# A graph layer's first pass over the matrix: matmuls on fp32 words as they are, in place of matmuls on high and low parts

## What was changed

Both operands of the first pass's matmuls become the loaded tiles themselves, type F32: one matmul for each `b` and `u`, four a tile. The buffers of the parts and the ScalarE and VectorE instructions that fill them go. The load of a node tile waits on TensorE's count of halves (`halves_used`, which begins at 4) in place of the count of parted node tiles (`x_parted`, which began at 2); the load of a matrix tile no longer waits for parts. TensorE waits for the loads themselves.

```diff
--- before.py
+++ after.py
@@ -59,16 +59,6 @@
 
 
 
-        with ExitStack() as first_layer:
-            def over(name, shape, dt=F32R):
-                return first_layer.enter_context(nc.sbuf_tensor(name, shape, dt))
-            over("over_ring_low", [P, 6144], F32)
-            a_parts = [over(f"a_parts{i}", [P, 2, CH]) for i in range(2)]
-            over("over_high0", [P, N - 1024], F32)
-            a_parts.append(over("a_parts2", [P, 2, CH]))
-            over("over_high1", [P, N - 1024], F32)
-            a_parts.append(over("a_parts3", [P, 2, CH]))
-            x_parts = over("x_parts", [P, 2, 2, 2 * P])
         ring = sb("ring", [P, 4 * BW], F32)
         low = sb("low", [P, 4096], F32)
         high = sb("high", [P, 2, N], F32)
@@ -170,10 +160,6 @@
         a_in = [sem(f"a_in{s}") for s in range(4)]
         x_in = [sem(f"x_in{s}") for s in range(2)]
         halves_used = sem("halves_used")
-        x_high = sem("x_high")
-        x_parted = sem("x_parted")
-        a_high = sem("a_high")
-        a_parted = sem("a_parted")
         a_signed = sem("a_signed")
         coded = sem("coded")
         bits_step = sem("bits_step")
@@ -270,13 +256,12 @@
                     for k in range(G8):
                         tile = sp.snap(C * T + (g * G8 + k))
                         x_tile = sp.snap(C * RB + (g * G8 + k))
-                        x_free, signed, parted = sp.snap(tile + 1), sp.snap(tile + 5), sp.snap(tile * 2 + 2)
-
-                        sp.wait_ge(x_parted, x_free)
+                        used, signed = sp.snap(tile * 2 + 2), sp.snap(tile + 5)
+
+                        sp.wait_ge(halves_used, used)
                         sp.dma_start(x_slot[k % 2], xx[bass.ds(x_tile, 1), :, :].rearrange("r p n -> p (r n)")).then_inc(x_in[k % 2], 16)
 
                         sp.wait_ge(a_signed, signed)
-                        sp.wait_ge(a_parted, parted)
                         sp.dma_start(a_slot[k % 4], a_tiles[bass.ds(tile, 1), :, :].rearrange("r p n -> p (r n)")).then_inc(a_in[k % 4], 16)
 
             sp.wait_ge(halves_used, NBLK * T * 2 + 4)
@@ -452,13 +437,7 @@
                 for k in range(G8):
                     n = C * T + g * G8
 
-                    act.wait_ge(x_in[k % 2], (C * (T // 2) + g * (G8 // 2) + (k // 2 + 1)) * 16)
-                    act.wait_ge(halves_used, n * 2 + (2 * k + 2))
-                    nc.scalar.activation(x_parts[:, k % 2, 0, :], x_slot[k % 2], ACT.Copy).then_inc(x_high, 1)
                     act.wait_ge(a_in[k % 4], (C * (T // 4) + g * 2 + (k // 4 + 1)) * 16)
-                    for u in range(2):
-                        act.wait_ge(halves_used, n * 2 + (2 * k + u + 1))
-                        nc.scalar.activation(a_parts[(2 * k + u) % 4][:, 0, :], a_slot[k % 4][:, u * CH:(u + 1) * CH], ACT.Copy).then_inc(a_high, 1)
 
                     act.wait_ge(coded, n + (k + 1))
                     nc.scalar.activation(sgn[:, k % 2, :], a_slot[k % 4], ACT.Sign, scale=-1.0).then_inc(a_signed, 1)
@@ -632,16 +611,13 @@
                     with pe.Fori(0, NG) as g:
                         for k in range(G8):
                             n = (Cp * 2 + par) * T + g * G8
-                            pe.wait_ge(x_parted, n + (k + 3))
+                            tiles_before = (Cp * 2 + par) * T
+                            pe.wait_ge(x_in[k % 2], (tiles_before + g * G8 + (k // 2 * 2 + 2)) * 8)
+                            pe.wait_ge(a_in[k % 4], (tiles_before + g * G8 + (k // 4 * 4 + 4)) * 4)
                             for u in range(2):
-                                a_high_part, a_low_part = (a_parts[(2 * k + u) % 4][:, part, :] for part in range(2))
-                                pe.wait_ge(a_parted, n * 2 + (2 * k + u + 9))
                                 for b in range(2):
-                                    x_high_part, x_low_part = (x_parts[:, k % 2, part, b * P:(b + 1) * P] for part in range(2))
-                                    o = agg_ps[par][b][u][:, :]
-                                    nc.tensor.matmul(o, x_low_part, a_high_part, start=False, stop=True, skip_group_check=True)
-                                    nc.tensor.matmul(o, x_high_part, a_low_part, start=False, stop=True, skip_group_check=True)
-                                    mm = nc.tensor.matmul(o, x_high_part, a_high_part, start=False, stop=True, skip_group_check=True)
+                                    mm = nc.tensor.matmul(agg_ps[par][b][u][:, :], x_slot[k % 2][:, b * P:(b + 1) * P], a_slot[k % 4][:, u * CH:(u + 1) * CH],
+                                                          start=False, stop=True, skip_group_check=True)
                                 mm.then_inc(halves_used, 1)
 
             pe.wait_ge(agg_out, 8 + 4 * NBLK)
@@ -899,8 +875,6 @@
                 dve.wait_ge(chain, steps[0])
 
             dve.sem_inc(coded, 2)
-            dve.sem_inc(x_parted, 2)
-            dve.sem_inc(a_parted, 8)
             nc.vector.memset(code_bits, 0).then_inc(bits_step, 1)
             nc.vector.memset(ones_u8[:, :], 1.0).then_inc(ones_ok, 1)
             dve.wait_ge(eps_in, 16)
@@ -911,12 +885,6 @@
                     for k in range(G8):
                         n1 = C * T + g * G8 + (k + 1)
 
-                        dve.wait_ge(x_high, n1)
-                        nc.vector.tensor_tensor(x_parts[:, k % 2, 1, :], x_slot[k % 2], x_parts[:, k % 2, 0, :], ALU.subtract).then_inc(x_parted, 1)
-                        for u in range(2):
-                            a = a_parts[(2 * k + u) % 4]
-                            dve.wait_ge(a_high, C * (2 * T) + g * (2 * G8) + (2 * k + u + 1))
-                            nc.vector.tensor_tensor(a[:, 1, :], a_slot[k % 4][:, u * CH:(u + 1) * CH], a[:, 0, :], ALU.subtract).then_inc(a_parted, 1)
                         dve.wait_ge(a_signed, n1 + 8)
                         nc.vector.tensor_scalar(codes[:, bass.ds(C * T + g * G8 + k, 1), :].rearrange("p r n -> p (r n)"),
                                                 sgn[:, k % 2, :], 1.0, None, ALU.add).then_inc(coded, 1)
```

## The program it belongs to

```python
def _cxin_conv(x, a, eps, W, b):
    ax = a @ x
    h = ax + (1.0 + eps[0]) * ax
    for i in range(L):
        h = jax.nn.relu(h @ W[i].T + b[i])
    return h
out1 = _cxin_conv(x1, G1, eps1, W1, b1)      # G1 = G2 = adj
out2 = _cxin_conv(x2, G2, eps2, W2, b2)
merged = jnp.concatenate((out1, out2), axis=1)
return merged @ Wm.T + bm
...
x = _layernorm(x + _L0_gnn_ref(x, L0_gnn_x2, adj, adj, ...), axis=-1)
x = _layernorm(x + _L1_gnn_ref(x, adj, adj, ...), axis=-1)
```

## The kernel as it stood

| | |
|---|---|
| time, median of 2 runs (lowest to highest) | 2188.69 us (2186.91 to 2190.48) |
| span of the profiled execution | 2186.5 us |
| PE busy over the span | 1970.4 us (90%) |
| DVE, ACT busy over the span | 1812.8 us (83%), 1152.3 us (53%) |
| 110 to 220 us, in the first pass: PE, DVE, ACT busy of 110.0 us | 107.0, 95.9, 92.7 us |
| the same stretch: granted clock, DMA share, GB/s | 1.00, 0.69, 222 |
| PE idle ahead of its first matmuls (line 631, zeros) | 14.4 us, 14.3 of them for the constants |

### One profiled run, no edit

How to read it: one execution, slowest core, us unless ns; L and a number is a source line. 1 busy time by engine, 2 the same in 40 slices (tenths; PEclk the granted TensorE clock), 3 DMA queues, 4 the chain that set the end, 5 groups by cost and what they waited for, 6 DMA issues and landing times.

```text
span 2186.5 us, 34315 instructions
## 1 busy us (share of the span) xinstructions
PE 1970.4 (90%) x8040; PEld 946.4 (43%) x8119; DVE 1812.8 (83%) x3167; ACT 1152.3 (53%) x1762; POOL 24.2 (1%) x51
## 2 busy tenths in 40 slices
PE   7999999994339999998999998999998999999795
PEld 5777777563213333333333333333333333333242
DVE  6888888436999889987989988888987888898577
ACT  6888888636415554444544444545444554544222
POOL 1000000000000000000000000000000000000000
PEclk9999999985559999999999999999999999999998
DMA  6667677230011222212222212222212121213344
GB/s 192 221 221 223 217 219 222 74 92 16 0 48 49 72 65 80 72 49 74 71 72 73 72 48 81 64 72 72 72 58 86 48 72 48 96 57 117 92 141 121
DMA packets 139796, 209.93 MB, mean 96 GB/s; under 512 B 11136, under 2 KB 77584, under 8 KB 139712
## 3 DMA queue, kind: packets, MB, share of 16 engines
q1 hardware_dynamic: 136384, 197.88, 28.9%
q0 software_dynamic: 3328, 11.23, 1.3%
HBM read 190.67 MB, written 18.40 MB: 96 GB/s over the span
## 4 chain that ended last, share of the span: by engine, by line
PE 61%; DVE 13%; DMA 9%; issue 9%; ACT 5%; DVEq 2%; SPq 1%; ACTq 0%; POOL 0%; POOLq 0%
PE bank L789 27%; PE bank L781 10%; PE bank L794 8%; DMA ring<-a_tiles 6%; PE bank L767 5%; PE bank L766 4%; DVE high L1015 4%; DMA codes<-rden_dram 3%; PE bank L654 2%; ACT low L464 2%; ACT a_parts L461 1%; DVE codes L921 1%; DVE weights L1054 1%; ACT high L553 1%; DVE x_parts L915 1%
## 5 line engine op out<-in xcount | busy, mean ns | idle before, releaser
L789 PE MATMUL bank<-high,low 128*128 128x512 f32 x1536 | 790.8, 597 | 7.1 <-DVE high L1075 7.1
L553 ACT ACTIVATE high<-bank,e_nat 128x512 f32<-128x512 f32 x512 | 350.1, 687 | 559.0 <-PE bank L767 557.7
L1075 DVE TENSOR_TENSOR high<-high,ring 128x512 f32<-128x512 f32 x768 | 527.3, 687 | 132.6 <-ACT high L553 114.5
L1015 DVE SCALAR_TENSOR_TENSOR high<-codes,e_sc,high 128x512 f32<-128x512 f32 (+1 forms) x861 | 628.1, 745 | 2.3 <-issue 1.3
L789 PEld LDWEIGHTS bank<-high,low 128*128 128x128 f32 x1536 | 289.7, 191 | 214.9 <-issue 105.8
L781 PE MATMUL bank<-ring,low 128*128 128x512 f32 x512 | 271.9, 613 | 21.2 <-DVE ring L1068 20.7
L642 PE MATMUL bank<-a_parts,x_parts 128*128 128x512 f32 x512 | 208.2, 407 | 11.5 <-DVE a_parts L919 10.6
L553 ACT ACTIVATE high<-weights,e_nat 128x512 f32<-128x512 f32 x256 | 183.2, 715 | 65.5 <-PE bank L794 57.4
L767 PE MATMUL bank<-high,ones 128*128 128x512 bf16 x514 | 195.8, 381 | 8.0 <-issue 6.4
L643 PE MATMUL bank<-a_parts,x_parts 128*128 128x512 f32 x512 | 200.7, 392 | 0.0
L644 PE MATMUL bank<-a_parts,x_parts 128*128 128x512 f32 x512 | 200.2, 391 | 0.0
(11 more groups left out here) (151 smaller groups left out, 1402.5 us busy)
## 6 DMA issues: line engine op xcount, KB each, us to landing
ring<-a_tiles SPq DMA_DIRECT2D x256, 512.0 KB, 4.5
low<-xx SPq DMA_DIRECT2D x128, 128.0 KB, 3.1
low<-h_dram SPq DMA_DIRECT2D x64, 256.0 KB, 2.8
agg_dram<-low POOLq DMA_DIRECT2D x8, 768.0 KB, 4.9
codes<-agg_dram SPq DMA_DIRECT2D x8, 768.0 KB, 6.6
codes<-rden_dram SPq DMA_DIRECT2D x8, 768.0 KB, 9.2
h_dram<-low SPq DMA_DIRECT2D x14, 256.0 KB, 3.7
ht_dram<-high SPq DMA_DIRECT2D x8, 256.0 KB, 3.1
```

The costliest lines, as they stand in the source:

```text
L553: nc.scalar.activation(ebuf[n % 6], logits_in, ACT.Exp, bias=e_nat[:, bass.ds(C * RB + g * G8 + k, 1), v:v + 1].rearrange("p a b -> p (a b ...
L789: nc.tensor.matmul(num_ps[n % HEADS][:, :], hk, wbuf[n % 3], start=False, stop=True, skip_group_check=True).then_inc(s.w_used, 1)
L1015: nc.vector.scalar_tensor_tensor(out=macc[v % HEADS], in0=code, scalar=e, in1=macc[v % HEADS], op0=ALU.subtract, op1=ALU.min).then_inc(s.m ...
L1075: nc.vector.tensor_tensor(wbuf[n % 3], ebuf[n % 6], a2_slot[k // 2][:, k % 2, :], ALU.mult).then_inc(s.w_ready, 1)
```

## Forecast, written ahead of the run

The first pass was taken to be bound by a round of loads with two tiles overlapping: 0.33 + 4.1 + 3.44 us, 3.9 us a tile, about 503 us, 121 more than 382. Forecast 2310 us, range 2250 to 2365.

## On the chip

Slower: a run takes 6.8% more time than it did.

| | before | after |
|---|---|---|
| time, median of 2 runs (lowest to highest), us | 2188.69 (2186.91 to 2190.48) | 2336.7 (2334.69 to 2338.72) |
| span of the profiled execution, us | 2186.5 | 2337.1 |
| first pass: from its first weight load (zeros) to the first weight load of the dense layers, us | 14.3 to 399.2: 384.9 | 13.7 to 543.0: 529.3 |

The kernel became slower: ratio 1.0678, 95% interval 1.066 to 1.0696. Of the 150.6 us between the two spans, 144.4 lie in the first pass, the only place where the code differs.

A forecast was written before the change was run, and what follows sets the result against it.

The forecast's parts named there:

- The price of the matmuls: First pass, PE: four fp32 matmuls take 3.44 us a tile against 2.7 for twelve; by PE alone 58 us more.
- The round of loads: First pass, x and a loads: only two tiles overlap, 7.9 us for two, 3.9 a tile, 121 us more.
- That the loads, and not the engines, would leave PE waiting: First pass: PE would now wait for loads about half a microsecond per tile.
- The way to the other side: First pass: fp32 matmul costs one record, 0.43 us; 3.1 us a tile, about 2200 us, no change; within 2% chance 0.05.

## Looking back

### Why the prediction was right in direction, and where its sizes were off

*The mechanism.* The forecast was 2310 us: slower, by two costs on the path. One is a dearer row of matmuls: four on plain fp32 words take longer than twelve on parts. The other is a round of loads: the load of a node tile waits until TensorE has finished the tile two earlier, and the load of the matrix tile stands behind it, so only two tiles overlap. The kernel took 2336.7 us. The main cause of the measured slowdown is both costs together, the round being the larger: with four slots for the node tiles in place of two, and the same four fp32 matmuls, the first pass fell from 529.3 to 447.2 us, so the round had cost 82 us there (the whole kernel fell by 73 us, from 2336.7 to 2263.3). The 62 us by which those 447.2 still stand above the 384.9 of the kernel before are the price of the matmuls.

*The price of the matmuls* was foretold as 0.86 us each, 3.44 us a tile, 58 us in all. It was read where the second pass already multiplies plain fp32 words. With four slots for the node tiles, where TensorE waits for no load any more, the first pass measured 3.44 us a tile and 62 us. "Four in place of twelve" counts instructions; four times 0.86 us is more than twelve times 0.23 us.

*The round of loads* was the step whose size was off: 3.9 us a tile and 121 us for the pass, against 4.1 and 144 measured. Its terms, for two tiles, were 0.33 us from the node tile's load to the matrix tile's, 4.1 us of landing and 3.44 us of matmuls. The trace has about 0.2 us from the finish to the first of these loads, which was left out; 0.59 us to the second, where 0.33 was only how long the issue itself lasts; 3.6 us in the mean from the matrix tile's issue to the first use of the tile, with the DMA engines busy 0.50 of the time in place of 0.69; and 3.67 us of matmuls to the modelled end of the last one, not 3.44 to the start that could follow it. Their sum is 8.1 us, 4.0 a tile. So the landing was put 0.5 us too long and the rest 0.7 us too short: that the forecast of 3.9 came within 0.2 us is in part luck, as the errors largely cancel. The last 0.1 us is in the trace too: to the tile's first matmul it is 3.8 us in the mean, not 3.6. Tiles that PE did not wait for were first used, by ScalarE, 3.4 us after the issue, but their matmuls began after 3.8, because the tile ahead still held PE: a landing shorter than its share earns nothing, while a longer one (they range from 3.1 to 4.5 us) is paid in full. With 3.8 the sum is 8.2, the 4.1 us a tile measured.

*That the loads, and not the engines, would leave PE waiting* was foretold as half a microsecond a tile. PE's busy time from 110 to 220 us fell from 107.0 to 95.4 us, which leaves it idle about 0.5 us a tile. With half of the matmuls left out a tile still took 3.4 us; with half of the matmuls and four slots for the node tiles it took 2.0 us at 328 GB/s. So it is the number of loads under way that held the pass, neither the loads' rate nor the matmuls alone. And the new wait of the node tile's load alone, put into the kernel before, cost it 289 us, without any change of its matmuls; part of that is TensorE's lower clock.

*What was not foreseen:* about 10 us in the second pass, whose code is the same. From the first to the last of its weighted-sum matmuls it took 1380.3 us before and 1390.0 after; some 3.5 us were gained elsewhere. The waits of ScalarE there that nothing visible ends (us in total, times, longest), in the kernel after:

```profile
ACT L532 <- issue: 19.3, 3, 7.2
```

Before, these three stalls total 8.1 us. They are 18.4 to 19.7 us in all four kernels with plain fp32 matmuls in the first pass, and 10.1 us in the kernel before with the new wait, whose second pass takes 1380.9 us. They go with the changed program, then, and not with the waits of the first pass. In each of the three, before and after, two to four loads of the instruction queue fall (8 KB each); whether ScalarE waits for these was not tried, and the cause stays open.

*The way to the other side,* a matmul on fp32 words at one record's price of 0.43 us, about 2200 us, did not come: the records come in twos here as well, 1024 for 512 matmuls, and a matmul takes 0.86 us.

### What to carry to other kernels

Count a matmul's price, not matmuls: read it from the distance between starts where the kernel already uses that type. When a conversion stage goes, look at what it did for the loads: its copies had been a second set of buffers, and a slot that was free as soon as its parts existed became a slot that is free only when the matmuls are done. With n tiles in turn, the pace is no better than (wait to issue + landing + matmuls) / n, here 8.2 / 2 = 4.1 us a tile; work out that quotient from the trace before waits are moved.

### What the runs showed of the hardware

The granted clock came into it where PE's gaps grew. In the kernel after, with waits of up to 1.8 us ahead of a tile between 100 and 340 us, it stayed at 1.00. With half of the matmuls left out and waits of up to 3.3 us it was 0.95, and in the kernel before with the new wait, with waits of up to 4.0 us, it was 0.84: there a 2.7 us gap was followed by 1.7 us near full pace, and then by matmuls 0.43 us apart in place of 0.23, at a granted clock of 0.50. The Trainium skill, "TensorE: Matmul & The Clock Gate", section "What's actually happening", has two levels, 1.2 and 2.4 GHz; the two distances agree nearly with that. So a wait of PE can be paid twice: the new wait alone made 289 us, where the round at full clock had been worked out at 170. The matmuls at the lower clock, 1.4 us for two tiles, are about 90 us of the difference, by an estimate from that trace.
